# Three reorderings in the expert stage of a transformer block: a table load, a mask build and one gather chunk

## The edit

A gelu activation of one column, with its output unused, follows the last instruction of the search on ScalarE. `prepare(3, 1)` on VectorE stands ahead of `gates(1, 1, 0)`. On GpSimd the fourth chunk of expert 7's rows is gathered after the scatters of expert 5 instead of before them.

```diff
                 for r in range(ROUNDS):
                     count_signs(half, r)
 
+            nc.scalar.activation(silu[:, 1, 0:1], b2_sb[:, 0:1], ACT.Gelu_apprx_tanh)
+
...
             scatter(3, 1)
             gather(6, range(1, CC))
             scatter(4, 0)
-            gather(7, range(CC))
+            gather(7, range(0, 3))
             scatter(5, 1)
+            gather(7, range(3, CC))
             scatter(6, 0)
...
             prepare(2, 0)
             gates(0, 0, 0)
             index(2, 0, 1)
+            prepare(3, 1)
             gates(1, 1, 0)
-            prepare(3, 1)
             index(3, 1, 1)
             expert_out(0, 0)
```

## The program it belongs to

```python
def _L0_ffn_ref(x, Ws, bs, W1, b1, W2, b2):
    xf = x.reshape(N, D)                                # N = 4096, D = 128
    route_prob = jax.nn.softmax(xf @ Ws + bs, axis=-1).T
    route_vals, routes = jax.lax.top_k(route_prob, k)   # k = 512, E = 8
    xin = xf[routes]
    h = jax.nn.gelu(jnp.einsum('ekd,edf->ekf', xin, W1) + b1[:, None, :])   # F = 512
    out = jnp.einsum('ekf,efd->ekd', h, W2) + b2[:, None, :]
    out = out * route_vals[..., None]
    final = jnp.zeros((N, D), dtype=x.dtype).at[routes.reshape(-1)].add(out.reshape(-1, D))
    return final.reshape(B, S, D)
...
x = x + gb * _L0_ffn_ref(h, ...)
```

## Where the time went without the edit

| what | value |
|---|---|
| median of three runs | 475.97 us |
| the profiled execution: its own time | 476.46 us |
| the profiled execution: its span | 474.6 us |
| granted TensorE clock, mean | 0.887 of full |
| PE busy | 367.5 us (77%) |
| DVE (VectorE) busy | 299.6 us (63%) |
| ACT (ScalarE) busy | 309.0 us (65%) |
| POOL (GpSimd) busy | 195.6 us (41%) |

### Its profile

The page is one execution under the profiler, slowest core; times in us unless marked ns, Lnnn a source line. Parts: engine busy times, 40 slices in busy tenths (PEclk is TensorE's granted clock), DMA queues, the critical chain, the costliest instruction groups (busy, mean ns, idle before and its releaser), DMA issues.

```text
span 474.6 us, 7382 instructions
## 1 busy us (share of the span) xinstructions
PE 367.5 (77%) x2368; PEld 135.3 (29%) x2368; DVE 299.6 (63%) x902; ACT 309.0 (65%) x389; POOL 195.6 (41%) x190
## 2 busy tenths in 40 slices
PE   3489899899899999999999999420127996987840
PEld 2213233233232233233233122210015653443320
DVE  4756749859769769769769554679985562440100
ACT  1288999999999998998998999225503342241310
POOL 6634324334334235235135012010007588888754
PEclk9879999999999999999999999755555899797985
DMA  4663303133133132232222200131002355453522
GB/s 113 160 218 96 92 23 82 56 104 80 50 108 83 57 101 77 68 93 68 72 67 68 73 22 1 60 106 37 1 1 81 101 116 104 107 97 58 103 22 22
DMA packets 41023, 36.16 MB, mean 76 GB/s; under 512 B 4460, under 2 KB 38540, under 8 KB 40724
## 3 DMA queue, kind: packets, MB, share of 16 engines
q1 hardware_dynamic: 33972, 28.41, 20.9%
q0 software_dynamic: 6144, 6.43, 8.1%
q10 hardware_dynamic: 864, 0.79, 0.7%
HBM read 14.33 MB, written 8.54 MB: 48 GB/s over the span
## 4 chain that ended last, share of the span: by engine, by line
PE 43%; DVE 19%; ACT 10%; issue 10%; POOL 9%; DMA 4%; ACTq 1%; POOLq 1%; DVEq 0%
PE pv_ps L1455 16%; PE s_ps L1441 11%; ACT probs L478 10%; POOL out L724 7%; DVE qk_aug L1174 4%; PE pv_ps L1629 2%; PE m_ps L1465 2%; DVE k_rest L798 2%; PE m_ps L1376 2%; PE m_ps L1369 2%; PE m_ps L1353 2%; DVE k_part L800 2%; PE s_ps L1619 2%; POOL qk_aug L710 2%; PE s_ps L1606 1%
## 5 line engine op out<-in xcount | busy, mean ns | idle before, releaser
L478 ACT ACTIVATE probs<-s_ps 128x1024 f32<-128x1024 f32 x256 | 252.7, 1025 | 31.0 <-PE s_ps L1441 30.2
L1455 PE MATMUL pv_ps<-probs,v_aug 128*32 128x512 f32 x1024 | 137.2, 608 | 0.1
L1441 PE MATMUL s_ps<-qk_aug 64*128 64x512 bf16 x512 | 100.3, 391 | 16.0 <-ACT probs L478 8.6
L1441 PEld LDWEIGHTS s_ps<-qk_aug 64*128 64x128 bf16 x512 | 24.6, 93 | 154.7 <-ACT probs L478 119.7
L724 POOL DMA_INDIRECT out<-more,idx_out x32 | 52.9, 1654 | 14.3 <-issue 8.8
L710 POOL DMA_INDIRECT qk_aug<-h_rows,idx_in x32 | 33.7, 1053 | 58.3 <-issue 53.5
L882 DVE STREAM_TRANSPOSE pv_sb<-pv_ps 128x512 f32<-128x512 f32 x32 | 22.7, 710 | 26.1 <-PE pv_ps L1455 26.1
L595 POOL TENSOR_SCALAR ve<-mv 128x4 f32<-128x4 f32 x15 | 3.4, 229 | 71.3 <-DVE mv L768 70.4
L614 POOL CAST q_part<-qf 128x512 bf16<-128x512 f32 x7 | 7.5, 1067 | 57.7 <-DVE qf L791 57.7
L1629 PE MATMUL pv_ps<-probs,more 128*128 128x512 f32 x56 | 30.2, 687 | 0.0
L1455 PEld LDWEIGHTS pv_ps<-probs,v_aug 128*32 128x32 f32 x1024 | 20.2, 108 | 30.3 <-issue 29.1
(11 more groups left out here) (207 smaller groups left out, 555.3 us busy)
## 6 DMA issues: line engine op xcount, KB each, us to landing
qk_aug<-q_part SPq DMA_DIRECT2D x48, 128.0 KB, 2.4
qk_aug<-k_part SPq DMA_DIRECT2D x42, 128.0 KB, 2.4
h_rows<-h2e SPq DMA_DIRECT2D x8, 528.0 KB, 3.2
more<-in_w SPq DMA_DIRECT2D x16, 256.0 KB, 3.4
mod_b<-mod_rows SPq DMA_DIRECT2D x2, 1280.0 KB, 7.7
x_in_sb<-in_x SPq DMA_DIRECT2D x8, 256.0 KB, 3.2
out<-x SPq DMA_DIRECT2D x8, 256.0 KB, 2.3
qk_aug<-k_part ACTq DMA_DIRECT2D x6, 128.0 KB, 3.5
```

Of the source, the lines that this page charges most:

```text
L478: nc.scalar.activation(probs[u % 4][:, 2 * half:2 * half + 2, :], s_ps[:, 2 * half:2 * half + 2, :], ACT.Exp).then_inc(s["exp_done"], 1)
L1441: ins = mm(s_ps[:, 2 * half + j, :], k_aug[b.par][rows_of, pair_of, kt * P:(kt + 1) * P], q_aug[b.par][rows_of, pair_of, :], start=True, s ...
L1455: ins = mm(pv_ps[32 * j:32 * j + VC, hg % 2, :], v_aug[b.par][:, kt, hg * HG + j, :], probs[u % 4][:, j, :], start=kt == 0, stop=kt == T - ...
```

## On the chip

Slower: a run takes 1.4% more time than it did.

The changed kernel took 482.29 us (median of four runs, 482.26 to 483.08) against 476.01 us for the kernel before: a ratio of 1.0137, 95% interval 1.0119 to 1.0154. It is slower by 6.3 us.

A forecast was written before the change was run, and what follows sets the result against it. Only the late gather was taken to set the end, through TensorE's order and expert 6's scatters: +8.8 us at the low clock, 6.3 at the full one, table and masks 0. Forecast 484.5 us, between 481.8 and 486.5; slower 0.94.

The forecast's parts named there:

- the late chunk: GpSimd's fourth gather of expert 7, behind expert 5's scatters: expert 6's second product 7.9 us later, end +8.8 us at low clock.
- The half clock after the idle stretch: TensorE, expert 6's second product: after some 8.7 us idle its eight matmuls take 6.18 instead of 3.67 us, +2.5 us.
- The table load: ScalarE's 1.28 us gelu load, moved behind the search: free there, but nothing starts sooner, 0 us.
- The masks: Fourth expert's masks ready about a microsecond sooner, but TensorE's queue sets the matmuls reading them at 373.41 us: 0 us.
- The other side: If expert 6's second product did not wait for expert 7's late gather, expert 5's earlier scatters would show: about 474.7 us.

## Review

### Why the prediction was right, and where it was wrong

The main cause is the late chunk. Moving the fourth gather of expert 7 behind the four scatters of expert 5 makes the kernel 7.5 us slower by itself (483.45 against 475.94 us), and with that gather put back the changed kernel takes 474.31 us. It acts through TensorE's order: TensorE transposes all of expert 7's rows before it runs expert 6's second product, so that product, expert 6's output and expert 6's scatters all wait for the chunk. With the product moved ahead of the transposes the kernel took 475.95 us, late chunk and all. Below, the slot is the place in GpSimd's order where that gather was issued before and where expert 5's scatters start now.

The forecast was 484.5 us, a little under its own sum (476 + 8.8), and 482.29 us was measured. It also gave 6.3 us as the loss with expert 6's second product at the full clock, and 6.3 us is what the medians differ by (482.29 - 476.01). That match is chance: in the trace the product ran at the half clock, and the loss is 8.76 us behind the slot less what was gained ahead of it. Step by step:

- The late chunk, forecast +8.8 us. This step held. In the trace the stretch from the slot to the last scatter grew by 8.76 us. The product began 10.75 us after that slot instead of 3.03 (forecast 7.9 us later, measured 7.7); it took 6.45 instead of 3.67 us (forecast 2.5 us more, measured 2.8); and of the 2.56 us between the ready output and its scatters, which had been a wait for the previous scatters' landing, 0.83 us were left. 7.72 + 2.78 - 1.73 = 8.77 us. As forecast, expert 7 had room behind them: its first scatter waited 2.51 us for expert 6's to land, as before (2.54 us).
- The half clock after the idle stretch, inside that sum. Held: eight unneeded matmuls in the stretch in which TensorE idled for 8.6 us brought the product back to 3.67 us and the kernel to 479.53 us, 2.8 us less. That the sum fits to 0.1 us is partly luck: in the profiled execution of the kernel with nothing but the late chunk, the clock rose during the product, which took 5.03 us behind 8.64 us of idleness, and the stretch grew by 7.48 us only. The Trainium skill, in "TensorE: Matmul & The Clock Gate", section "What's actually happening", gives the two levels, 1.2 GHz when idle or cold and 2.4 GHz when busy; the granted clock of 0.50 at 450 to 454 us in the changed kernel is the lower one.
- The table load, forecast 0. Held: moving the load alone gave 475.67 against 475.85 us, with an interval of 0.9985 to 1.0010. The load took 1.28 us at either place, and no matmul waited for it before. The Trainium skill gives about 1283 ns for it in "ScalarE: Activation LUTs", section "What ACT_TABLE_LOAD costs", and the trace agrees. Its section "Table sets: the hidden batching unit" says that cheap functions are in every set; the trace agrees in that ScalarE's copies between the early load and the first gelu brought no second load.
- The masks, forecast 0 because "TensorE's queue sets them". This is the step that failed. It was read from one execution, in which TensorE ran at the half clock until about 371 us. The first product's matmuls ahead of that place then took 3.70 us, and the masks were ready behind them in time. In most executions (27 of the 41 of the kernel before that fall plainly into a group by their mean clock) the clock rises some 5 us sooner. Traces of two kernels with that early rise and with the masks late, the late chunk alone and the table alone, show what follows: those matmuls take 2.0 us, and TensorE waits 0.93 and 0.40 us for the masks. The masks alone gave 474.22 against 475.55 us in executions with the early rise, 1.3 us, and nothing in the others (476.42 against 476.27 us).
- The remainder. The profiled execution of before had the late rise and that of the changed kernel the early one, with the masks ready: 2.16 us less between the first gather and the slot. Some 0.8 us of it came with the early rise, as two executions with the early rise and late masks needed 84.48 and 84.59 us for that stretch, against 85.33 us before; the other 1.3 us are the masks. Another 0.76 us lie ahead of the first gather, which the eight profiled executions reach between 354.60 and 355.65 us; no run shows a move to be the cause. That is why a sum that starts from the trace of before comes out too high, the forecast by 2.2 us. The kernel with the late chunk alone, which lacks what the masks give, took 483.45 us, nearer to the forecast.
- The other side, forecast 474.7 us if expert 6's second product did not stand behind the late chunk, since the scatters' earlier start would then show. This did not hold. With the product moved ahead the kernel took 475.95 us. Its executions at a mean clock of 0.893 or more took 474.69 us, but that is the early masks: with the chunk put back instead such executions took 474.04 us.

What was missing there is expert 7. When I expected 472 to 473.5 us of the kernel with the product moved ahead, I again took expert 7's chain behind the late chunk to have room. It has little: GpSimd idled for 4.79 us ahead of its scatters there instead of the usual 2.5 us, so the chunk's delay reaches the end by a second way once the first is opened.

### What to carry to other kernels

A gather that is moved behind other work on its queue has to be followed to the first instruction that stands behind its consumer on an engine that runs its instructions in the order of the program, not to the consumer alone: here expert 7's rows held back expert 6's product. A zero that rests on "that engine was busy anyway" holds only at the clock of the execution that was read; where the granted clock is at half in such a stretch, work out the same step at the full clock too. And of two moves made together, one can hide the other: 1.6 us of gain were in this change (475.94 against 474.31 us with the gather put back), under a loss of 8 us (482.29 against 474.31 us).

### What the runs showed of the hardware

TensorE's clock rose at different times behind the same work. In the kernel before it stayed at the half level through 364 to 370 us, with TensorE busy for all of 6 us; in the executions with the early rise it was at the full level from 367 us on. The Trainium skill, in "TensorE: Matmul & The Clock Gate", section "What's actually happening", calls it "run-variable" how many matmuls of one and the same kernel run at the lower level; these runs agree: with the same TensorE instructions ahead of them the same matmuls of the first product took 3.70 and 3.75 us in two of the eight profiled executions and 2.0 us in six, and the time of the rise splits the executions of one kernel into two groups 0.7 us apart, or 2.2 us apart once the masks are early.

The same idleness of TensorE did not always cost the same: behind 8.59 us of it the eight matmuls of the second product took 6.45 us in one execution, behind 8.64 us 5.03 us in another, and 3.67 us where the stretch was filled with unneeded matmuls.

GpSimd's issue of a gather chunk took 0.95 us while VectorE was idle (at 365.50 us in the changed kernel), and 1.37 and 1.44 us at 369.09 and 370.76 us, where VectorE was building masks or gates. In no kernel here was this tested by itself, so the cause is not shown, nor whether it cost any time.
